# Two more clock fillers behind each piece's products in the token stream

**Trace summary.** One profiled execution on the slowest core, in us unless ns is written; L12 is line 12 of the kernel. 1 busy time (PEld: TensorE's weight loads), 2 busy tenths in 40 slices (PEclk: granted clock), 3 DMA queues, 4 the chain that ended last, 5 costly groups with the idle time before them and its releaser, 6 DMA issues.

```text
span 373.8 us, 5772 instructions; the slowest of 8 cores (367.8 to 373.8 us)
## 1 busy us (share of the span) xinstructions
PE 307.4 (82%) x2183; PEld 215.5 (58%) x2183; DVE 222.2 (59%) x476; ACT 146.9 (39%) x412; POOL 17.6 (5%) x32
## 2 busy tenths in 40 slices
PE   0443856887796899999988789999999899989987
PEld 0000012232232226669977777588988778979987
DVE  0355879878878881525776744873887583235122
ACT  2000002420521341326645235935686346337553
POOL 2000000000000000003000200240000002000000
PEclk9999599896999599899999899999999989999999
DMA  7999999999999999952993186000057400003890
GB/s 184 323 342 341 345 344 339 335 327 330 342 344 344 347 319 327 322 186 64 281 346 133 30 231 204 2 0 2 0 174 226 167 0 2 0 2 99 291 270 25
DMA packets 16301, 77.45 MB, mean 207 GB/s; under 512 B 1809, under 2 KB 2321, under 8 KB 15378
## 3 DMA queue, kind: packets, MB, share of 16 engines
q1 hardware_dynamic: 16274, 77.09, 63.0%
HBM read 77.02 MB, written 0.07 MB: 206 GB/s over the span
## 4 chain that ended last, share of the span: by engine, by line
PE 50%; DMA 26%; DVE 14%; ACT 6%; issue 2%; POOL 0%; SPq 0%; DVEq 0%; ACTq 0%
PE banks L179 48%; DMA big<-tok_w 20%; DMA wslot<-ffn 6%; DVE big L257 5%; ACT big L1299 2%; DVE big L1327 1%; DVE stat L298 1%; ACT weights L488 1%; DVE eg L1099 1%; ACT big L1307 1%; POOL big L1273 0%; PE banks L328 0%; SPq L223 0%; DVE xT L311 0%; DVE hN L826 0%
## 5 line engine op out<-in xcount | busy, mean ns | idle before, releaser
L257 DVE TENSOR_TENSOR big<-big,weights 128x1536 f32<-128x1536 f32 (+1 forms) x54 | 90.9, 1698 | 38.0 <-DMA big<-tok_w 37.1
L179 PE MATMUL banks<-big,side 128*32 128x512 f32 (+1 forms) x330 | 68.2, 705 | 46.3 <-DVE big L257 46.3
L179 PE MATMUL banks<-weights 128*128 128x128 f32 (+3 forms) x590 | 80.1, 358 | 0.7 <-ACT weights L488 0.7
L179 PEld LDWEIGHTS banks<-weights 128*128 128x128 f32 (+2 forms) x590 | 56.9, 171 | 30.8 <-issue 25.6
L179 PEld LDWEIGHTS banks<-big,side 128*32 128x32 f32 x330 | 10.2, 117 | 81.8 <-DVE big L257 65.5
L179 PE MATMUL banks<-wslot,hid 128*128 128x128 f32 x324 | 43.3, 278 | 0.9 <-DVE zN L765 0.5
L179 PE MATMUL banks<-xT,wslot 128*128 128x128 f32 x280 | 38.9, 285 | 5.3 <-DMA wslot<-ffn 2.0
L179 PEld LDWEIGHTS banks<-wslot,hid 128*128 128x128 f32 x324 | 39.8, 194 | 1.4 <-DVE hid L751 0.6
L179 PEld LDWEIGHTS banks<-xT,wslot 128*128 128x128 f32 x280 | 35.0, 198 | 7.0 <-DVE hid L751 3.6
L179 PE MATMUL banks<-big 128*128 128x128 f32 (+5 forms) x182 | 28.1, 317 | 0.8 <-DVE big L1022 0.4
L765 DVE SCALAR_TENSOR_TENSOR hN<-banks,gate,hN 128x128 f32<-128x128 f32 x27 | 9.5, 351 | 29.0 <-PE banks L179 29.0
(11 more groups left out here) (365 smaller groups left out, 330.5 us busy)
## 6 DMA issues: line engine op xcount, KB each, us to landing
big<-tok_w SPq DMA_DIRECT2D x51, 768.0 KB, 15.4
wslot<-ffn SPq DMA_DIRECT2D x36, 512.0 KB, 5.6
weights<-pack SPq DMA_DIRECT2D x3, 1193.5 KB, 22.0
wslot<-ffn SPq DMA_DIRECT2D x9, 384.0 KB, 7.8
weights<-pack SPq DMA_DIRECT2D x1, 2934.5 KB, 15.6
weights<-tok_m SPq DMA_DIRECT2D x1, 1728.0 KB, 15.8
weights<-pack SPq DMA_DIRECT2D x1, 1194.0 KB, 10.3
weights<-pack SPq DMA_DIRECT2D x1, 1116.0 KB, 12.1
```

Of the source, the lines that this page charges most:

```text
L179: return nc.tensor.matmul(o, l, r, start=start, stop=stop, skip_group_check=True, **kw)
L257: o.tell(V.tensor_tensor(w, w, m.unsqueeze(2).to_broadcast([128, n, ET, D]), ALU.mult), "tok_masked")
```

**Timings so far.**

| | us |
|---|---|
| median of three runs (373.74 to 376.32) | 373.9 |
| the profiled execution's own time | 375.61 |
| its span on the slowest core (core 3) | 373.8 |
| spans of the eight cores | 367.8 to 373.8 |
| PE busy in the span | 307.4 (82%) |
| DVE busy | 222.2 (59%) |
| ACT (ScalarE) busy | 146.9 (39%) |
| HBM read | 77.02 MB, 206 GB/s over the span |

**Task.**

```python
def _L0_tok_ref(x, weight, bias, mask):      # x (64, 5000), weight (16, 5000, 128)
    W = weight * mask[None, :, :]            # mask (5000, 128)
    return jnp.einsum('bg,egp->bep', x, W) + bias[None, :, :]

def _L0_attn_ref(x, ...):                    # x: layer norm of the tokens
    lin = lambda h, W, b: jnp.einsum('bti,oi->bto', h, W) + b
    Q_f, K_f, V_f, Q_t, K_t, V_t = ...       # six such projections
    ctx_f = jax.nn.softmax(Q_f * K_f, axis=-1) * V_f
    scores_t = jnp.einsum('bti,btj->btij', Q_t, K_t)
    ctx_t = jnp.einsum('btij,btj->bti', jax.nn.softmax(scores_t, axis=-1), V_t)
    return ctx_f + ctx_t

h = _L0_tok_ref(x, L0_tok_weight, L0_tok_bias, L0_tok_mask)
h = h + _L0_attn_ref(_layernorm(h), ...)
h = h + _L0_ffn_ref(_layernorm(h), ...)      # then layers 1, 2 and 3
```

**Modification.** Behind the products of a piece, and behind the hidden step if there is one, PE runs two fillers into 128 columns of the token bank that this group does not use. The pieces are those from piece 12 on and up to nine from the end, and of each group from its third piece on: index 12 of group 0, 2 to 12 of groups 1 and 2, and 2 to 5 of group 3, 27 pieces and 54 fillers in all. Since they read the identity out of the first pack of weights, PE waits for that pack once, at piece 12.

```diff
@@ -285,6 +285,10 @@
                 o.tell(last, "tok_used")
                 if g:
                     a0_hidden_pe(pe, o, g - 1, u - first_piece[g])
+                if u == 12:
+                    pe.wait_ge(*done("pack0", 48))
+                if 12 <= u < PIECES - 9 and u - first_piece[g] > 1:
+                    keep_warm(2, bank(tok_bank(g + 1), 0, 128))
                 if g == GROUPS - 1 and 9 < u - first_piece[g] < 12:
                     keep_warm(3, bank(0, 0, 128))
```

**Predicted.** The DMA stream bounds the time up to about 140 us. Holding PE's clock in group 3 saves 3.5 us, about 1 us hidden, so about 2.5 us on such a core; counted as 2.2 us: 371.7 us, range 369.5 to 374.8.

**Effect.** Faster: a run takes 0.61% less time than it did.

| | before | after |
|---|---|---|
| median of 20 runs each, us | 374.73 | 372.88 |
| ratio, with its 95% interval | | 0.9939 [0.9917, 0.9961] |
| spans of the eight cores, profiled execution, us | 367.8 to 373.8, mean 371.1 | 366.5 to 370.7, mean 368.3 |
| mean granted clock of a core | 0.936 to 0.954 | 0.963 to 0.981 |
| PE busy on the slowest core, us | 307.4 | 314.3 |

The kernel is 0.6% faster, 2.3 us (0.0061 x 374.7). A few disturbed executions are in the medians and not in the ratio.

The account below looks back on a forecast made before the run.

Parts of the forecast that it names:

- PE's clock in the last group: In group 3 PE idles between pieces and its clock falls to 0.50; fillers hold it, for 2.2 us of gain.
- The stream hides the rest: Up to about 140 us DMA bounds the time; last pieces still come when DMA brings them, with PE some 4 us behind.
- The closing run keeps its length and starts earlier: PE's gapless run from 133.48 to 146.9 us, started by an exponential, was to start and end about 2.5 us earlier.
- The sum of the shift: Path to group 3's exponential: 0.87 us per two product groups, about 0.9 projections, 0.87 scores; 3.5 us, about 1 hidden.
- The shape of the fall: Near 122 us, PE's clock was taken to fall once to 0.50, until about 132 us; other cores may lose it elsewhere.
- In groups 0 to 2 fillers bring nothing to the end: In groups 0 to 2 PE's idling and lost clock delay only work that the stream hides, so fillers there gain nothing.
- The price of the fillers: Two fillers take 0.63 us; with a piece's products 1.7 us of its 2.3 us, falling into PE's idle time.
- The prediction's way to the slower side: If the clock falls anyway, group 3's four filled pieces take 3.2 us against 2.3 each: 3.6 us behind, 377.5 us; chance 0.06.

**Why the prediction was right in its time, and where its steps held or missed.**

It forecast 371.7 us (369.5 to 374.8), 2.2 us less than before, from one cause: PE's clock in the last group. Measured were 372.88 us and a ratio of 0.9939 [0.9917, 0.9961], 2.3 us less; the time itself is 1.2 us above the forecast, of which 0.8 us is the kernel before: 374.7 us in the median of 20 runs, and not the 373.9 of three.

**The main cause is the granted clock between 115 and 140 us,** while PE works on the last of the stream's four groups of pieces. The fillers (dummy products of 128 columns, two behind a piece) keep PE busy between pieces. Before, each core spent 3.4 to 10.2 us of that stretch at half speed (1.2 GHz), 6.4 us in the mean; with the change none did. The first exponential of the attention step hidden in the last group, which waits for PE's score products, starts 2.1 us earlier in the mean of the cores, and the stream's products end 2.1 us earlier. The fillers of the last group alone kept most of it (0.9952 [0.9926, 0.9978]), the ones of the earlier groups alone nothing that the time shows (0.9999 [0.9964, 1.0033]), and 16 of the 54 fillers, from the third group's tenth piece on, gave the whole of it (0.9926 [0.9890, 0.9963]). Over the 56 cores of seven kernels (before, the change, and five with part of its fillers), the time by which PE's products of the stream end behind VectorE's last masking rose with a core's time at the half clock, from 2.6 us with little or none to 4.7 us near 6.8.

**"The stream hides the rest": right.** The masking of the last piece ends at 139.8 us before and 139.7 after, DMA being busy all the time. All the gain up to there is in how far PE stands behind.

**"The closing run keeps its length and starts earlier": right.** This is PE's unbroken run through the last hidden steps and the last pieces. It waits for the exponential: from there to the end of the stream's products it is 12.59 us before and 12.58 after in the mean of the cores. The prediction put the shift at 2.5 us on such a core and 2.2 us of gain overall; core 3 moved by 3.0 us, the mean core by 2.1 us.

**The sum of the shift: three terms off, and their errors partly cancel.** The prediction took 0.87 us for each of two product groups, 0.9 for the projections between them and 0.87 for the scores, 3.5 us in all, less 1 us hidden behind VectorE's masking. On core 3 the way runs from the first product group (122.01 us before, 121.83 after) over VectorE's first reduction of the projections (L510, L514) and the next masking to the second product group, the scores and the exponential (132.31 and 129.28 us). Before, and then after:

```profile
125.13 0.29 DVE L510 TENSOR_REDUCE small<-banks 128x1 f32<-128x128 f32 x1 [1.04 <-PE banks L179]
...
128.69 1.93 PE L179 MATMUL banks<-big,side 128*32 128x512 f32 x6 [1.04 <-DVE big L257]
```

```profile
123.55 0.29 DVE L514 TENSOR_REDUCE small<-banks 128x1 f32<-128x128 f32 x1
...
127.11 1.06 PE L179 MATMUL banks<-big,side 128*32 128x512 f32 x6 [1.08 <-DVE big L257]
```

Up to the reduction it took 3.12 us and takes 1.72, 1.40 less: 0.87 for the products, and so 0.53 and not 0.9 for the projections. VectorE's part is 3.56 us in both and hides nothing of it. From the second product group to the exponential it took 3.62 us and takes 2.17, 1.45 less: 0.87 for the products, 0.59 and not 0.87 for the scores (1.73 to 1.14 us). That is 2.85 us in place of 3.5, and nothing hidden in place of 1.0; the last 0.18 us is an earlier start. On the other cores the second part reads alike: from VectorE's reduction to the exponential seven of eight cores took 7.0 to 7.4 us before, and all eight take 5.7 after. The third product group in this stretch runs beside VectorE and is on the way in neither kernel. With steps this far off, a gain forecast within 0.1 us of the measured one is in part luck.

**The shape of the fall: missed.** The prediction took one fall, from 122 to 132 us, off the slowest core. Only that core had it so. Four others fell twice, near 121 us and again near 128, one only near 119 us, for 6.8 us, and two only near 127 us. Its sum of 3.5 us at the half clock, less 1 us hidden, was thus made for a core that is not typical. It then took off 0.3 us for other cores; the mean core, at half speed for 6.4 us and not 10.2, moved by 2.1 us. The experiments showed both places: fillers at the later two of the last group's four filled pieces alone gave 0.9950 [0.9918, 0.9982], against an expectation of 0.999 to 1.002 made with one fall in mind; at the earlier two alone they gave 0.9978 [0.9953, 1.0002].

**"In groups 0 to 2 fillers bring nothing to the end": right in the time, but not for the last pieces of the third group.** The fillers of these groups alone, without the last group's, showed no gain (0.9999), yet the exponential came 0.65 us earlier and two of eight cores no longer fell. With the last group's fillers alone, one core was busy just 1.63 us of the 4 us up to 114 us and fell there, and another at 118 us had its exponential 3 us late. With fillers on four more pieces no core fell between 115 and 140 us; that is one execution of each kernel, and their times (0.9952 and 0.9926) have intervals that overlap. Where a piece is hidden, its clock may still matter to the work that comes next.

**The price of the fillers: right in kind.** Two take 0.71 us, where 0.63 was expected, and they fall into idle time: 1.08 us of it is still there ahead of the scores. Four per piece showed the other side: the clock was as good, but VectorE now waited for the projections on five of eight cores, 0.45 us in the mean of the eight against 0.05, and PE ended 0.4 us later behind the last masking. The ratio was 0.9972 [0.9935, 1.0010], which does not exclude the change's own. The prediction's way to the slower side, a clock that falls in spite of the fillers, came on none of eight cores in the last group. It did come in the third group, where the stream hides it. Core 5 of after has fillers behind the pieces on both sides of the fall at 98.3 us:

```profile
94.00:98.00 4.00, 1.98 (x13) 0.75 (x11) 3.79 (x7) 2.26 (x9) 0.00 (x0) 1.00 0.98 333
98.00:102.00 4.00, 3.85 (x15) 0.82 (x16) 4.00 (x4) 0.82 (x4) 0.00 (x0) 0.57 1.00 353
```

PE was idle for 1.84 us there, waiting for VectorE. PE's products of the stream ended as far behind the last masking on this core (2.67 us) as in the mean (2.64). Two fillers per piece made a fall rare here, and did not rule it out.

**Not foreseen:** a fall near 147 us, behind the stream, that seven of eight cores had before and four with the change. It costs 1.4 us where it comes, so three cores fewer are 0.5 us in the mean, a fifth of the 2.6 us by which the first expert layer starts earlier. Core 7, before and then after, shows it there and gone:

```profile
146.00:150.00 4.00, 3.56 (x19) 2.62 (x18) 1.11 (x4) 0.85 (x4) 0.00 (x0) 0.85 1.04 341
150.00:154.00 4.00, 4.00 (x23) 3.56 (x23) 1.90 (x6) 0.80 (x3) 0.00 (x0) 0.73 0.95 299
```

```profile
146.00:150.00 4.00, 3.74 (x26) 3.38 (x27) 1.96 (x7) 1.17 (x5) 0.00 (x0) 1.00 1.01 333
150.00:154.00 4.00, 3.59 (x26) 1.72 (x25) 2.18 (x6) 2.23 (x4) 0.00 (x0) 1.00 1.00 326
```

What decides whether a core has it stays open. It came on 22 of 24 cores of the three kernels that have no fillers at the later pieces of the last group and on 21 of 40 of the five that have; that is a count from one execution each, and no run was made to isolate it. From the first expert layer to the end nothing moved: 203.7 us before and 203.5 after.

**The clock gate.** The place of the fall differs between cores that run the same program: before, it began at 119, 121, 122 or 127 us. The Trainium skill, page "TensorE: Matmul & The Clock Gate", section "What's actually happening", says that the gate watches how busy PE has recently been, on a period that runs free of the kernel, so that one kernel changes clock at different points. This case agrees with it as far as eight cores with four different places can. The same section says that the throttled state is the default and that activity releases it. In the traces the stream's falls fit that: they came where PE idled between pieces (2.01 us busy from 118 to 122 us on core 7 before, with the fall at 121.5), and between 115 and 140 us none came with the change. The falls near 147 us fit it less plainly: core 7 before was busy for 3.56 us of the 4 us in which the fall began.

**What to carry to other kernels.**

In a stage that DMA paces, PE idles between pieces and may lose its clock; that cost nothing that the time shows until the first work that PE itself is behind on, so look for that work and hold the clock from a few pieces ahead of it. Read the granted clock on every core, in short stretches, before you size a fall: the slowest core's fall need not be the usual one. And size a gain along the path of waits, stretch by stretch, with both engines in it. Size fillers to the idle time: two per piece (0.71 us in a piece of 2.3 us) were hidden, and four (1.16 us) delayed VectorE on five of eight cores.

**What the hardware showed that was not expected.**

- Eight cores with one program had their first fall in that stretch at 119 to 127 us, and spent 3.4 to 10.2 us at the half clock; the differences of their spans (367.8 to 373.8 us) are larger than the change's whole gain.
- One us stretches read 1.00 or 0.50, with other values only where the clock changed, though eight cores ran float32 products at up to 4.00 us busy of 4.
- The clock fell near 147 us on seven of eight cores before the change, though PE was busy there: 3.56 us of 4 on core 7.
- A gap of 1.1 to 1.6 us of PE near 127 us, with the stretches around it filled, left the clock at 1.00 on all eight cores of the change; before the change core 7, busy 1.76 us of 4 there with a gap of 2.2 us, lost it.
